# Gate stage of a cross-attention and feed-forward kernel: the 64-row chunks of two groups side by side, and rows clipped one operation sooner

**Profile.** The page is one execution under the profiler, slowest core; times in us unless marked ns, Lnnn a source line. Parts: engine busy times, 40 slices in busy tenths (PEclk is TensorE's granted clock), DMA queues, the critical chain, the costliest instruction groups (busy, mean ns, idle before and its releaser), DMA issues.

```text
span 372.6 us, 9824 instructions
## 1 busy us (share of the span) xinstructions
PE 350.9 (94%) x3415; PEld 259.0 (70%) x3415; DVE 337.0 (90%) x608; ACT 282.6 (76%) x530; POOL 197.8 (53%) x355
## 2 busy tenths in 40 slices
PE   7899999999999999999999999999879898986995
PEld 4678888888888888878888888888634343333552
DVE  2669999999999999999999999989976899996997
ACT  1488886898788887887677778687768988748990
POOL 4633576665576665556666567642414565620342
PEclk9999999999999999999999999999999999999998
DMA  7921001110111110011110000000000000000344
GB/s 223 257 64 28 27 26 37 38 28 26 26 26 39 40 29 26 25 27 33 31 39 25 25 11 22 15 12 3 2 1 2 0 0 2 0 2 2 131 152 169
DMA packets 19750, 15.57 MB, mean 42 GB/s; under 512 B 2426, under 2 KB 19452, under 8 KB 19708
## 3 DMA queue, kind: packets, MB, share of 16 engines
q1 hardware_dynamic: 18704, 14.16, 13.0%
q10 hardware_dynamic: 1004, 0.86, 0.8%
HBM read 10.82 MB, written 4.19 MB: 40 GB/s over the span
## 4 chain that ended last, share of the span: by engine, by line
DVE 40%; PE 38%; issue 12%; ACT 8%; DMA 1%; DVEq 1%; POOL 0%; ACTq 0%; POOLq 0%
DVE mx L983 11%; PE ps_g L498 8%; DVE sp L998 6%; PE ps_s L486 5%; PE ps_g L516 4%; PE ps_g L473 4%; PE ps_g L440 4%; DVE HMAX L1252 3%; DVE o L1050 3%; PE ps_g L644 2%; PE ps_g L424 2%; PE ps_g L426 2%; DVE y L1333 2%; DVE X L1095 2%; DVE stats L1105 2%
## 5 line engine op out<-in xcount | busy, mean ns | idle before, releaser
L713 ACT ACTIVATE pT<-ps_g 128x512 f32<-128x512 f32 x124 | 67.3, 594 | 46.7 <-PE ps_g L498 46.6
L983 DVE TENSOR_REDUCE mx<-ps_s 128x16 f32<-128x2048 f32 x32 | 73.2, 2286 | 6.0 <-PE ps_s L486 4.4
L998 DVE SCALAR_TENSOR_TENSOR sp<-ps_s,mc 128x1024 f32<-128x1024 f32 x64 | 74.2, 1198 | 0.1
L498 PE MATMUL ps_g<-consts_sb,sp 128*128 128x128 f32 x496 | 67.7, 279 | 0.7 <-ACT vaug L755 0.7
L719 ACT ACTIVATE pT<-pT 128x1024 f32<-128x1024 f32 x62 | 65.6, 1058 | 1.9
L498 PEld LDWEIGHTS ps_g<-consts_sb,sp 128*128 128x128 f32 x496 | 53.2, 141 | 17.0 <-issue 15.7
L899 POOL TENSOR_TENSOR vareps<-mv,eps_sb 128x1 f32<-128x1 f32 x32 | 6.2, 192 | 75.8 <-DVE mv L1075 75.8
L962 POOL TENSOR_TENSOR Hb<-Hb,upc 128x512 f32<-128x512 f32 x23 | 29.9, 1314 | 27.0 <-ACT upc L844 27.0
L486 PE MATMUL ps_s<-km,qT 32*128 32x256 f32 x512 | 36.7, 400 | 1.0 <-ACT km L744 1.0
L440 PE MATMUL ps_g<-xhT,wq 128*128 128x128 f32 x256 | 34.7, 279 | 0.0
L473 PE MATMUL ps_g<-wo,attnT 128*128 128x256 f32 x124 | 33.0, 389 | 1.4 <-DVE attnT L1059 1.2
(11 more groups left out here) (183 smaller groups left out, 745.3 us busy)
## 6 DMA issues: line engine op xcount, KB each, us to landing
X<-in_x SPq DMA_DIRECT2D x32, 128.0 KB, 2.3
out<-y SPq DMA_DIRECT2D x15, 256.0 KB, 2.2
ctx<-in_ctxT SPq DMA_DIRECT2D x32, 64.0 KB, 1.8
ctx<-in_ctxT SPq DMA_DIRECT2D x32, 32.0 KB, 2.0
wd_f<-in_w_down SPq DMA_DIRECT2D x1, 704.0 KB, 4.4
wg_f<-in_w_gate SPq DMA_DIRECT2D x1, 640.0 KB, 5.6
wu_f<-in_w_up SPq DMA_DIRECT2D x1, 640.0 KB, 6.3
wq<-in_Wq ACTq DMA_DIRECT2D x1, 256.0 KB, 4.3
```

Of the source, the lines that this page charges most:

```text
L498: mm = eng.transpose(bank[:, j * P:(j + 1) * P], sp[:, w, j * P:(j + 1) * P], ident[:, :])
L713: eng.activation(pT[:, w, :], bank[:, :], ACT.Relu, scale=-1.0).then_inc(s["act_neg"], 1)
L983: eng.tensor_reduce(mx[:, :, :], ps_s[:, :, :].rearrange("p w (j t) -> p w j t", j=4), AX.X, ALU.max).then_inc(s["dve_max"], 1)
L998: eng.scalar_tensor_tensor(out=sp[:, ws, :].rearrange("p w (j t) -> p (w j) t", j=4), in0=ps_s[:, ws, :].rearrange("p w (j t) -> p (w j) t ...
```

**Timings so far.**

- median of 3 runs: 373.64 us (373.24 to 375.85)
- profiled execution: its own time, and its span: 374.58 us, 372.6 us
- busy over the span: PE, DVE, ACT, POOL: 94%, 90%, 76%, 53%
- granted TensorE clock: 0.996
- silu of the gate stage (L838): 40 of mean 694 ns
- copy of `up` for GpSimd (L844): 23 of mean 592 ns
- clip of the rows, 1,024 columns (L1224): 7 of mean 962 ns
- product on VectorE (L1260): 16 of mean 682 ns
- product on GpSimd (L962): 23 of mean 1,314 ns

**Computes.**

```python
x = x + cross_attention(layernorm(x), ctx)          # x: 32 x 128 x 256, unchanged by the diff
x = x + ffn(layernorm(x))

def act_fake_quant(x, clip_factor):
    scale = sigmoid(clip_factor) * max(abs(x)) / 127          # one scale for the whole tensor
    return clip(round(x / scale), -128, 127) * scale

def ffn(x):                                          # w_gate, w_up: 704 x 256, w_down: 256 x 704
    xq = act_fake_quant(x, clip_x)
    gate = einsum('bsh,ih->bsi', xq, weight_fake_quant(w_gate))
    up = einsum('bsh,ih->bsi', xq, weight_fake_quant(w_up))
    h = act_fake_quant(silu(gate) * up, clip_down)   # needs the maximum over all of silu(gate) * up
    return einsum('bsi,hi->bsh', h, weight_fake_quant(w_down))
```

**Change tried.** TensorE no longer computes the 64-row chunk at the end of each group. In an odd group, behind chunk 0, eight matmuls compute the gate and up rows of both groups of the pair: neighbouring matmuls write to partitions 0 to 63 of one bank and 64 to 127 of the other. ScalarE's silu of the shared tile moves up behind the silu of chunk 0, and VectorE's shared product in front of the product of chunk 2. VectorE clips the rows of group g+2 in front of the maximum of chunk 4 instead of behind it, takes the maxima of chunks 0 to 2 of a group in one operation (but for the last group), and ends the last group in another order. GpSimd's product of chunk 3 waits for that clip.

```diff
@@ TensorE @@
             def gate_up(g, m):
                 i = 5 * g + m
-                cols = slice(m * P, m * P + (P if m < 5 else LASTM))
-                if m < 5:
-                    gate, up = ps_gate[i % 2][:, :], ps_up[i % 3]
-                    wait(eng, s["act_silu"], i - 1)
-                else:
-                    rows = slice(LASTM * (g % 2), LASTM * (g % 2) + LASTM)
-                    gate, up = ps_t[0][rows, :], ps_t[1][rows, :]
-                    wait(eng, s["act_silu5"], g // 2)
+                cols = slice(m * P, m * P + P)
+                gate, up = ps_gate[i % 2][:, :], ps_up[i % 3]
+                wait(eng, s["act_silu"], i - 1)
...
+            def shared_gate_up(g):
+                wait(eng, s["act_silu5"], g // 2)
+                wait(eng, s["dve_hs"], g // 2)
+                cols = slice(5 * P, I)
+                for even_gate in (True, False):
+                    for k in range(KC):
+                        for half in range(2):
+                            rows = slice(LASTM * half, LASTM * half + LASTM)
+                            gates = (half == 0) == even_gate
+                            mm = eng.matmul(ps_t[0 if gates else 1][rows, :], (wgT if gates else wuT)[:, k, cols],
+                                            xqT[half][:, k, :], start=(k == 0), stop=(k == KC - 1))
+                mm.then_inc(s["pe_shared"], 1)
...
-                for m in range(M6):
+                for m in range(5):
                     gate_up(g, m)
+                    if m == 0 and g % 2:
+                        shared_gate_up(g)
                     if m == 1:
                         turn_x(g + 1)
@@ ScalarE @@
             for g in range(NG):
                 silu(g, 0)
+                if g % 2:
+                    eng.wait_ge(s["pe_shared"], g // 2 + 1)
+                    eng.activation(hidden(g, 5), ps_t[0][:, :], ACT.Silu, scale=gate_scale[:, 5:6]) \
+                       .then_inc(s["act_silu5"], 1)
                 silu(g, 1)
                 round_x(g + 2)
                 silu(g, 2)
                 silu(g, 3)
                 silu(g, 4)
-                if g % 2:
-                    eng.wait_ge(s["pe_gate"], M6 * g + M6)
-                    eng.activation(hidden(g, 5), ps_t[0][:, :], ACT.Silu, scale=gate_scale[:, 5:6]) \
-                       .then_inc(s["act_silu5"], 1)
@@ GpSimd @@
                 for k, m in enumerate(GP[g]):
+                    if m == 3 and g + 2 < NG:
+                        eng.wait_ge(s["dve_xc"], g + 4)
@@ VectorE @@
             for g in range(NG - 1):
                 product(g, 0)
                 largest(g - 1, 3)
                 copy_xT(g + 1)
+                shared_product(g)
                 product(g, 2)
+                clip_x(g + 2)
                 largest(g - 1, 4)
-                clip_x(g + 2)
-                largest(g, 0)
-                largest(g, 1)
-                shared_product(g)
-                largest(g, 2)
+                largest(g, 0, 3)
                 if g % 2:
                     largest(g, 5)
             g = NG - 1
             product(g, 0)
             largest(g - 1, 3)
+            shared_product(g)
             product(g, 2)
             largest(g - 1, 4)
             largest(g, 0)
             largest(g, 1)
+            largest(g, 5)
             product(g, 4)
-            shared_product(g)
             largest(g, 2)
+            largest(g, 3)
             largest(g, 4)
-            largest(g, 3)
-            largest(g, 5)
```

More of the change, by code:

```diff
@@ L168, in xattn_ffn @@
             "pool_h pool_y "
-            "pe_small pe_wT pe_xqT pe_gate pe_up pe_y").split()}
+            "pe_small pe_wT pe_xqT pe_gate pe_up pe_shared pe_y").split()}
         with ExitStack() as phase_a:
@@ L645, in gate_up @@
                 mm.then_inc(s["pe_gate"], 1)
[L646 to L651, removed]
+                if i >= 3:
+                    read, count = up_read(i - 3)
+                    eng.wait_ge(s[read], count)
                 for k in range(KC):
@@ L836, in silu @@
                 i = 5 * g + m
-                eng.wait_ge(s["pe_gate"], M6 * g + m + 1)
+                eng.wait_ge(s["pe_gate"], 5 * g + m + 1)
                 eng.activation(hidden(g, m), ps_gate[i % 2][:, :], ACT.Silu, scale=gate_scale[:, m:m + 1]) \
@@ L841, in silu @@
                     k = GP[g].index(m)
-                    eng.wait_ge(s["pe_up"], M6 * g + m + 1)
+                    eng.wait_ge(s["pe_up"], 5 * g + m + 1)
                     wait(eng, s["pool_h"], 3 * (g - 1) + k + 1)
@@ L1236, in copy_xT, with largest @@
                     eng.wait_ge(s["pe_xqT"], g + 2)
-                    wait(eng, s["pe_up"], M6 * (g - 1))
+                    wait(eng, s["pe_up"], 5 * (g - 1))
+                    wait(eng, s["pe_shared"], g // 2)
                     eng.tensor_copy(xqT[g % 2][:, :, :].rearrange("p k t -> p (k t)"), ps_o.bitcast(BF16)) \
                        .then_inc(s["dve_xqT"], 1)
-            def largest(g, m):
+            def largest(g, m, n=1):
                 if g < 0:
@@ L1245, in largest @@
                 if m < 5:
-                    done, count = multiplied(g, m)
-                    eng.wait_ge(s[done], count)
-                    to = HMAX[:, g, m:m + 1]
+                    for chunk in range(m, m + n):
+                        done, count = multiplied(g, chunk)
+                        eng.wait_ge(s[done], count)
+                    to = HMAX[:, g, m:m + n]
                 else:
@@ L1251, in largest @@
                     to = HMAX5[:, g // 2:g // 2 + 1]
-                eng.tensor_reduce(to, hidden(g, m), AX.X, ALU.max, apply_absolute_value=True) \
+                eng.tensor_reduce(to, Hb[:, g, m:m + n, :] if n > 1 else hidden(g, m), AX.X, ALU.max,
+                                  apply_absolute_value=True) \
                    .then_inc(s["dve_hmax"], 1)
@@ L1265, in shared_product @@
                     eng.wait_ge(s["act_silu5"], g // 2 + 1)
-                    eng.wait_ge(s["pe_up"], M6 * g + M6)
+                    eng.wait_ge(s["pe_shared"], g // 2 + 1)
                     eng.tensor_tensor(hidden(g, 5), ps_t[1][:, :], hidden(g, 5), ALU.mult).then_inc(s["dve_hs"], 1)
@@ L1291, in _ @@
             largest(g, 1)
+            largest(g, 5)
             product(g, 4)
-            shared_product(g)
             largest(g, 2)
+            largest(g, 3)
             largest(g, 4)
-            largest(g, 3)
-            largest(g, 5)
-            eng.wait_ge(s["dve_hmax"], 5 * NG + NG // 2)
+            eng.wait_ge(s["dve_hmax"], 3 * NG + 2 + NG // 2)
             small_step(eng.tensor_reduce(hs[:, 0:5], HMAX[:, :, :].rearrange("p g m -> p m g"), AX.X, ALU.max))
```

**Estimate beforehand.** VectorE paced the gate stage; ScalarE's 11.82 us would bound it next. Four pairs saving 0.85 us give 3.4, plus about 0.9 at the end: 4.3, taken as 4.1, so 369.5 us, range 367.0 to 372.2.

**After the run.** New time over old: 0.9876, so faster.

| | before | after |
|---|---|---|
| median of 6 runs | 374.65 us (373.22 to 377.36) | 369.75 us (368.72 to 372.91) |
| profiled execution: its own time, span | 374.58, 372.6 us | 368.72, 366.7 us |
| gate stage in that execution | 54.80 us | 49.94 us |
| clips of 1,024 columns | 7 of mean 962 ns | 7 of mean 417 ns |

The ratio of the times is 0.9876, with a 95% interval of 0.9836 to 0.9917: faster by 1.2%, with 0.8% and 1.6% as bounds. The gate stage is counted here from the start of its first gate matmul (279.13 us before, 278.14 us after) to the start of VectorE's reduction of all the maxima (333.93 and 328.08 us). It lost 4.86 us in the two profiled executions, and the medians differ by 4.90 us; that the two agree to 0.04 us is chance, since six executions of one kernel spread over 4 us.

A forecast was written before the change was run, and what follows sets the result against it.

The forecast's parts named there:

- The ends: Gate stage's ends: after the last silu one product and three maxima, about 0.9 us less; first pair gains less, 4.3 taken as 4.1.
- VectorE sets the pace: Gate stage, two-group period of 13.04 us: VectorE busy 12.82, TensorE 12.03, ScalarE 11.82; TensorE waits for VectorE at an up bank.
- The clip: VectorE's clip beside a GpSimd product, 1.52 us, falls to about 0.5 with GpSimd held back: 1.0 us a pair.
- What keeps them apart: GpSimd's product held back behind VectorE's clip was to leave the clip undisturbed at about 0.5 us.
- Three maxima in one: VectorE's three maxima in one operation save perhaps 0.2 of 1.86 us, 0.4 us a pair.
- TensorE: 64-row matmuls: column halves running together lose half of them, freeing about 1 us a pair, busy time to 11.0 us.
- ScalarE as a bound of 11.82 us, period 12.2: Gate stage: ScalarE loses nothing, its 11.82 us plus 0.3 to 0.5 of waits give period 12.2, 0.85 us saved.
- The other side: Shared matmuls and silu delay odd groups' chunk 1, GpSimd's late chunk 3 holds maxima: 1.2 us a pair back, about 374.5 us.

**Why the prediction came out right, and which of its steps did not.**

The forecast was 369.5 us, 4.1 us less than before; the kernel took 369.75 us, and the gate stage lost 4.86 us. The main cause is that two costs went together: the clips of rows that ran into GpSimd's products, and TensorE's time for the 64-row chunks. With the clip alone put back the gate stage was 52.68 us, 2.74 more than the 49.94 of the change (0.25 of it from a lower granted clock at the stage's start); with 0.86 us a pair of TensorE's time alone put back it was 53.36 us, 3.42 more. Each alone brings less: the part of the diff on VectorE (earlier clip, merged maxima) saved 1.80 us of the gate stage by itself and the part with the chunks side by side 1.97, together 3.77 of the 4.86. Taken out of the changed kernel, they cost 2.89 and 3.06 us. That the time came within 0.3 us of the forecast is partly luck, as is shown below under "The ends".

**"VectorE sets the pace."** Half right: it did before, but TensorE's time counted too. With only the chunks changed VectorE was busy 12.58 of 12.58 us, and TensorE's saved time turned into waits for it. But that kernel was still 1.97 us shorter in the gate stage, half of it at the stage's ends, where VectorE had not been full before (11.86 of the first 16.22 us, 12.06 of the last 12.48). With only VectorE relieved no engine was full (TensorE 11.99, VectorE 11.43 and ScalarE 11.72 of 12.60 us): TensorE and ScalarE waited for each other by turns, ScalarE for 0.5 us at the start of an odd group, since the 64-row chunk gives ScalarE no silu in an even group. The limit right behind VectorE was this hand-over, and only both parts together passed both.

**The clip.** It was to fall from 1.52 us in one group of two to about 0.5; it fell to 0.42, and the other clip of a pair from 0.68 to 0.42, 1.36 us a pair where 1.0 was forecast. The mechanism is the one forecast: a clip that starts beside a GpSimd product lasts until that product is done. Before, product and clip began at 303.96 and 304.00 us and the clip ended at 305.52, about 0.2 us after the end of a product of 1.34 us. The shorter of the two clips fits the same account; it starts later in the product:

```profile
297.45 2.69 POOL L962 TENSOR_TENSOR Hb<-Hb,upc 128x512 f32<-128x512 f32 x2 [1.65 <-ACT upc L844]
298.33 0.68 DVE L1224 TENSOR_SCALAR xs<-xs 128x1024 bf16<-128x1024 int16 x1
```

The first of the two products there ends at about 298.79 us, the clip at 299.01. With the clip put back alone its mean was 944 ns against 417. The Trainium skill, page "SBUF — State Buffer", section "Who interferes with whom", says that a `tensor_scalar` of VectorE in a two-port mode and a GpSimd instruction lock each other out for the whole instruction, whichever comes first; by that rule a clip loses up to one GpSimd product, and this case's 1.10 us (1.52 less 0.42) agrees with it, as does the clip that started first and kept its 0.41 us with a product beginning 0.03 us before its end. No row here shows the clip's mode.

**What keeps them apart.** The forecast credited GpSimd's new wait. With this wait alone removed all clips stayed at 0.42 us and the stage at 49.91 us: the clip's earlier place, in which it starts before the product, does it all.

**Three maxima in one.** Forecast 0.4 us a pair; measured 1.74 us for one in place of 1.86 for three, 0.24 a pair. In the whole it is worth little: two kernels with the chunks side by side and the late clip, one with the maxima merged and one with them apart, had periods of 12.44 and 12.58 us, 0.14 us a pair.

**TensorE.** Right: two column halves run together, and the busy time of a period fell by 0.9 us where 1.0 was forecast. That ScalarE's time and not TensorE's would bound the rest was wrong: 0.86 us of matmuls added to each pair of the changed kernel came through whole, though TensorE had been idle for 0.6 us of 11.74. The chain runs through TensorE for 2.9 us up to the end of the eight 64-row matmuls, and ScalarE's silu of their result waits behind them. With VectorE's part of the diff alone, and so with TensorE's 0.85 us a period not saved, the period was 12.60 us, 0.86 more.

**ScalarE as a bound of 11.82 us, period 12.2.** This is the step that failed. The forecast took ScalarE's busy time before, 11.82 us, as a floor and added 0.3 to 0.5 us of waits. The same work had ScalarE busy for 11.47 us after, with 0.27 us of waits, and the period was 11.74 us. Busy time before held the whole duration of operations that stood alone, such as these silus of the kernel before:

```profile
299.11 0.69 ACT L838 ACTIVATE Hb<-ps_g,gate_scale 128x512 f32<-128x512 f32 x1 [0.73 <-PE ps_g L644]
299.97 0.69 ACT L838 ACTIVATE Hb<-ps_g,gate_scale 128x512 f32<-128x512 f32 x1 [0.18 <-PE ps_g L644]
```

A silu alone is 0.69 us, but when the next one waits behind it, the starts are 0.57 to 0.58 us apart. Rows after, from ScalarE's timeline, show it:

```profile
297.15 0.69 ACT L864 ACTIVATE Hb<-ps_g,gate_scale 128x512 f32<-128x512 f32 x1 [0.27 <-PE ps_g L659]
297.73 0.68 ACT L847 ACTIVATE Hb<-ps_g,gate_scale 128x512 f32<-128x512 f32 x1
298.30 0.59 ACT L853 COPY upc<-ps_s 128x512 f32<-128x512 f32 x1
298.77 1.17 ACT L841 ACTIVATE xs<-Z,small 128x1024 int16<-128x1024 f32 x1
299.82 1.27 ACT L847 ACTIVATE Hb<-ps_g,gate_scale 128x512 f32<-128x512 f32 x2
```

By such spacings (0.58, 0.47 and 1.05 us) its 11 silus, 6 copies and 2 roundings need 6.4 + 2.8 + 2.1 = 11.3 us. So ScalarE could run in less than its busy time before, and a period saved 1.31 us (13.05 to 11.74) and not 0.85. ScalarE wasn't a bound by itself either, as the matmuls added to TensorE show.

**The ends.** The first pair was to gain less; up to the first product of the third group it gained 1.76 us (16.22 to 14.46), more than a later period; why isn't shown. The end was to gain 0.9 us and gained 0.35 from the first product of the last group on (7.72 to 7.37 us). The forecast's own terms, a product and a maximum less, would be 1.3 us; it took 0.9 without saying why. The last silu was indeed no longer followed by the shared product, but VectorE came to it late, as the timeline after shows:

```profile
323.21 2.46 DVE L1266 TENSOR_REDUCE HMAX<-Hb 128x1 f32<-128x512 f32 x4
...
323.55 0.70 ACT L847 ACTIVATE Hb<-ps_g,gate_scale 128x512 f32<-128x512 f32 x1
...
325.58 0.68 DVE L1275 TENSOR_TENSOR Hb<-ps_s,Hb 128x512 f32<-128x512 f32 x1
...
326.18 1.86 DVE L1266 TENSOR_REDUCE HMAX<-Hb 128x1 f32<-128x512 f32 x3
```

The last silu ends at 324.25 us, and its product starts at 325.58, since four maxima stand in front of it. From the end of the last silu to the end of the stage it was 3.83 us after and 3.60 us before (330.33 to 333.93). VectorE is what counts at the end: it was busy 11.95 of the last 12.00 us, from the first product of the seventh group on. So 3.2 us up to the last group and 0.9 behind it were forecast, 4.51 and 0.35 were measured. The two errors have opposite signs, and the kernel before had a median of 373.64 us in the three runs that the forecast started from and 374.65 in six. So a sum that was 0.8 us short, from a start that was 1.0 us low, gave a time within 0.3 us. That closeness is luck.

**The other side.** That the shared matmuls and their silu would hold up the head of the odd group did happen, as a wait of 0.27 us of ScalarE in each pair, far below what was gained. GpSimd's chunk 3, held back behind the clip, cost nothing: without that wait the stage was 49.91 us against 49.94.

**What to carry to other kernels.**

When several engines are within some per cent of full, price a change by the next limits too, and those limits by the spacing of back-to-back operations, not by busy time: the same ScalarE work read 11.82 us when it stood in pieces and 11.47 us when it was dense. An idle share isn't slack where the engine's work stands in the chain between two others: TensorE, idle for 5% of a period, still passed on all of the 0.86 us a pair that was added at such a place. In this case the price of a clip could be read from whether it started inside a GpSimd product (0.68 to 1.52 us) or before it (0.42 us), and a shift by one operation in program order can be enough.

**What was not expected of the hardware.**

TensorE kept two 64-row streams side by side although they stood four instructions apart in the program: with the four matmuls of one column half placed before the four of the other, they still started in pairs 0.01 us apart, and the eight took 0.99 us in either order. The Trainium skill, page "TensorE: Matmul & The Clock Gate", section "The mechanism", says that matmuls start strictly in program order; this trace shows starts out of the order of the kernel's text between the two column halves, and the trace decides here. It doesn't show what changed the order, the chip or a step that built the program.

Going from full-width to 64-row matmuls and back cost TensorE about 0.13 us a block: full matmuls of 512 columns start 0.215 us apart, so four such steps are 0.86 us, and the block took 0.99 us from its first start to the next full matmul's. The old kernel paid it for each group's chunk (0.99 us from 297.48 to 298.47 us), the new one once a pair.
